# Cross-attention and FP4 FFN block: the second probability transpose moved forward in the sync queue, and the weight coding moved behind the fills

### What is the reference?

```python
def fp4_quant_dequant(x):                      # blocks of 16 along the last dim
    xb = x.reshape(shape[:-1] + (shape[-1] // 16, 16))
    scale = jnp.maximum(jnp.max(jnp.abs(xb), -1, keepdims=True) / 6.0, 1e-12)
    idx = jnp.searchsorted(_MID, jnp.abs(xb / scale))
    return (_GRID[idx] * jnp.sign(xb) * scale).reshape(shape)

# attention: q from layernorm(x), k and v from ctx (77 x 512), d_k = 32
scores = jnp.where(mask, einsum('bhqd,bhkd->bhqk', q, k) / sqrt(32), -1e9)
attn = einsum('bhqk,bhkd->bhqd', softmax(scores), v)
x = x + attn.reshape(...) @ Wo.T + bo
# FFN: inner width 1408
xq = fp4_quant_dequant(layernorm(x))
h = silu(xq @ fp4(w_gate).T) * (xq @ fp4(w_up).T)
x = x + fp4_quant_dequant(h) @ fp4(w_down).T
```

### What was edited?

Two orders change, and no instruction is added or taken away. In the sync engine's step the transpose of the second half of the probabilities is issued directly behind the first half, ahead of the three other transposes. In the preparation, ScalarE's two coding passes over a block of `w_down` rows come after the four attention fills between "quant" and "round", no longer one behind the first fill and one behind the second.

```diff
@@ sync engine, def step(n, j, values=None, keys=None)
                 if n is not None:
                     probabilities(n, 0)
+                    if values is not None:
+                        after(v_loaded, V_LOADS * (values + 1))
+                    probabilities(n, 1)
                 if a is not None:
                     xq_transposed(a)
                 if b is not None:
                     o_transposed(b)
                 if d is not None:
                     h_transposed(d)
-                if n is not None:
-                    if values is not None:
-                        after(v_loaded, V_LOADS * (values + 1))
-                    probabilities(n, 1)
@@ scalar engine, preparation
             scan(0)
             n = 0
-            uncoded = []
             for kind, what in plan:
                 if kind == "quant":
-                    uncoded = [(half, HALF, 2 * what + half + 1) for half in range(2)]
                     continue
                 if kind == "round":
+                    for half in range(2):
+                        weight_code(half, HALF, 2 * what + half + 1)
                     continue
                 ps = bank[n % 8]
                 act.wait_ge(prep_ps, n + 1)
...
                 ins.then_inc(prep_hi, 1)
-                if uncoded:
-                    weight_code(*uncoded.pop(0))
                 if n in scan_after:
                     scan(scan_after[n])
                 n += 1
```

### Where does the old version spend its time?

How to read it: one execution, slowest core, us unless ns; L and a number is a source line. 1 busy time by engine, 2 the same in 40 slices (tenths; PEclk the granted TensorE clock), 3 DMA queues, 4 the chain that set the end, 5 groups by cost and what they waited for, 6 DMA issues and landing times.

```text
span 1688.1 us, 43867 instructions
## 1 busy us (share of the span) xinstructions
PE 1464.2 (87%) x15235; PEld 939.1 (56%) x15300; DVE 1484.9 (88%) x2436; ACT 1262.4 (75%) x2415; POOL 391.9 (23%) x635
## 2 busy tenths in 40 slices
PE   4555799999999999999999999999999999999686
PEld 3343456665556655565555665556665556655443
DVE  5798699999999999999999999999999999999765
ACT  4666677788777887778877788777788777887531
POOL 4233221212212222222222122221212212122120
PEclk8776899999999999999999999999999999999889
DMA  7545587777777777776777777777777777777623
GB/s 263 181 128 117 120 162 169 164 160 178 165 177 160 162 176 170 163 161 161 175 177 171 157 161 166 174 174 155 167 168 178 170 163 160 160 178 161 139 74 95
DMA packets 718018, 272.71 MB, mean 162 GB/s; under 512 B 667578, under 2 KB 669526, under 8 KB 717982
## 3 DMA queue, kind: packets, MB, share of 16 engines
q1 hardware_dynamic: 716814, 272.06, 70.0%
q10 hardware_dynamic: 1168, 0.20, 0.1%
HBM read 73.75 MB, written 34.86 MB: 64 GB/s over the span
## 4 chain that ended last, share of the span: by engine, by line
DVE 37%; ACT 34%; issue 18%; PE 4%; DMA 3%; another core or an unknown queue 1%; DVEq 1%; ACTq 1%; SPq 1%; POOL 0%; POOLq 0%
ACT probs L1149 12%; DVE h_room L1497 7%; DVE h_sc L1461 6%; ACT h_room L1215 5%; ACT p_h L1172 5%; ACT L1149 5%; DVE h_room L1650 4%; ACT silu_g L1143 3%; DVE h_sc L1493 3%; DVE q_room L1630 3%; DVE x_sc L1461 3%; ACT q_room L1207 3%; DVE ln_stats L1614 2%; PE psum L777 2%; PE psum L851 1%
## 5 line engine op out<-in xcount | busy, mean ns | idle before, releaser
L851 PE MATMUL psum<-wguT,t_room 128*128 128x352 f16 x4096 | 648.8, 315 | 93.4 <-DMA t_room<-halves 77.1
L851 PEld LDWEIGHTS psum<-wguT,t_room 128*128 128x128 f16 x4096 | 393.0, 98 | 318.3 <-issue 85.8
L777 PE MATMUL psum<-wdT,ph_room 128*128 128x512 f16 x1408 | 317.6, 382 | 8.4 <-DVE io_room L1687 4.2
L1149 ACT ACTIVATE probs<-psum,neg_max 128x77 f32<-128x77 f32 x1024 | 234.0, 349 | 5.2 <-DVE neg_max L1656 4.5
L777 PEld LDWEIGHTS psum<-wdT,ph_room 128*128 128x128 f16 x1408 | 138.4, 98 | 177.1 <-issue 9.0
L686 POOL TENSOR_TENSOR io_room<-io_room,bo_all 128x512 f32<-128x512 f32 x64 | 82.5, 1289 | 595.7 <-DVE h_room L1650 568.6
L777 PE MATMUL psum<-t_room,wqT 128*128 128x128 bf16 x3072 | 198.6, 221 | 0.0
L777 PEld LDWEIGHTS psum<-t_room,wqT 128*128 128x128 bf16 x3072 | 188.1, 99 | 3.1
L777 PE MATMUL psum<-woT,t_room 128*128 128x512 bf16 x704 | 167.9, 388 | 12.1 <-issue 10.1
L1065 ACT ACTIVATE h_code<-h_room 128x1408 f16<-128x1408 bf16 (+2 forms) x94 | 107.9, 1152 | 68.2 <-DVE h_room L1497 68.0
L1143 ACT ACTIVATE silu_g<-psum,w_back 128x352 f32<-128x352 f32 x256 | 139.4, 544 | 23.4 <-PE psum L851 22.6
(11 more groups left out here) (135 smaller groups left out, 2292.9 us busy)
## 6 DMA issues: line engine op xcount, KB each, us to landing
io_room<-in_x_dram SPq DMA_DIRECT2D x128, 256.0 KB, 2.9
x_scratch<-x_new SPq DMA_DIRECT2D x64, 256.0 KB, 2.2
x_cur<-x_scratch SPq DMA_DIRECT2D x64, 256.0 KB, 2.7
out_dram<-io_room SPq DMA_DIRECT2D x64, 256.0 KB, 2.0
t_room<-halves SPq DMA_TRANSPOSE x192, 3.4
raw<-in_L_ffn_w_down_dram SPq DMA_DIRECT2D x4, 704.0 KB, 5.8
raw<-in_L_ffn_w_gate_dram SPq DMA_DIRECT2D x11, 256.0 KB, 2.6
raw<-in_L_ffn_w_up_dram SPq DMA_DIRECT2D x11, 256.0 KB, 2.9
```

Of the source, the lines that this page charges most:

```text
L777: ins = pe.matmul(dst, left(i), right(j), start=first and n == 0, stop=last and n == len(terms) - 1)
L851: ins = pe.matmul(ps[:, 0:CW], left[:, i, kc, :], wguT[:, which, j, kc, cols], start=(kc == 0 and i == HI), stop=(kc == KC - 1 and i == LO))
L1149: ins = act.activation(probs[:, h, 0:KEYS], score_ps[:, r, g, :], ACT.Exp, bias=neg_max[:, h:h + 1])
```

### What were the times without the change?

| | |
|---|---|
| time, median of 3 runs | 1689.06 us (1688.43 to 1689.86) |
| profiled execution, own time / span | 1689.86 us / 1688.1 us |
| PE busy | 1464.2 us, 87% |
| DVE busy | 1484.9 us, 88% |
| ACT busy | 1262.4 us, 75% |
| POOL busy | 391.9 us, 23% |
| mean granted TensorE clock | 0.963 |
| DMA queue q1, share of 16 engines | 70.0% |
| chain that ended last | DVE 37%, ACT 34%, issue 18%, PE 4%, DMA 3% |
| PE L851 idle for the DMA into `t_room` | 77.1 us |

### What was predicted before the run?

The prediction took a VectorE and ScalarE chain of about 23.3 us a step as the bound, with TensorE nearly full. It summed +16 us (sync queue) and -2 us (preparation) to +14 us: 1703 us, range 1686 to 1722.

### Faster or slower?

The kernel now needs 2.5% more time.

The changed kernel took 1730.13 us (median of 4 runs, 1726.54 to 1735.21) against 1688.74 us (1687.4 to 1689.86): ratio 1.0248, 95% interval 1.0218 to 1.0277, slower. The profiled execution took 1724.17 us with a span of 1722.4 us, 34.3 us over the span before; the medians lie 41.4 us apart.

A forecast was written before the change was run, and what follows sets the result against it.

The forecast's parts named there:

- What bounds the step before: Steady step of about 23.3 us: chain over VectorE and ScalarE, TensorE nearly full with one real stop of 1.28 us.
- The slack: Steady step: 0.24 us to spare at the scores and 0.6 us at the third gate/up chunk, together 0.8 us.
- The delay of the FFN input: Sync queue, steady step: FFN input's transpose issued about 0.9 us later, landing 0.9 to 1.2 us later; about 16 us in all.
- The preparation: Weight preparation: ScalarE no longer waits to code between fills, VectorE waits less; perhaps 2 us gained over four rounds.
- The earlier probabilities win nothing: Steady step: having the second probability transpose earlier gains nothing, since its matmuls come half a step later.
- The strongest way to the other side: Sync queue: moved transpose uses idle time, slack holds all delay, only preparation's 2 to 4 us gain left: 1686 us; faster 0.13.

### Why was the prediction wrong?

The forecast was 1703 us (1686 to 1722), slower; the kernel took 1730.13 against 1688.74 us, ratio 1.0248 (1.0218 to 1.0277). The forecast added two terms to 1689 us: +16 us because the FFN input's transpose is held in the sync queue, and -2 us in the preparation. The direction and the mechanism of the first were right, its size was half of the real one, and three smaller terms were wrong or missing.

The main cause of the loss is that the sync engine's queue runs in order, and a transpose that holds it for 1.92 us now stands ahead of the FFN input's transpose, which is on the way to TensorE. That closes a loop of about 23.9 us a step, where the old chain took 23.33 us, and the longer of the two sets the step: the 59 steps from tile 4 to tile 63 took 39.2 us more. Against 1688.27 us, the kernel took 1727.86 us with the queue's order changed alone, 1688.85 us with the preparation's part alone, 1698.5 us with the moved transpose behind the FFN input's, and 1690.65 us with only half of it ahead.

- **What bounds the step before** (the forecast: a VectorE and ScalarE chain, TensorE nearly full): right. The chain was DVE 37% and ACT 34%.
- **The slack** (the forecast: TensorE can start 0.24 us later before the scores and 0.6 us later before the third SiLU without delaying anything, 0.8 us in all): right. From the start of the first gate/up chunk to the third SiLU it takes 16.95 us before (from 801.36 to 818.31) and 16.17 us after (from 819.51 to 835.68), so 0.8 us were taken up.
- **The delay of the FFN input** (the forecast: its transpose is issued 0.9 us later and lands 0.9 to 1.2 us later): the step that failed, by its size. Counted from the end of the last probability copy, the FFN input's transpose was issued 1.20 us behind it in the kernel before (819.98 to 821.18) and 2.33 us behind it in the changed one (813.41 to 815.74): +1.13 us. The forecast had the queue free 2.1 us after the copy, which allows 0.2 us beside the 1.91 us of the transpose; the trace has 0.16 us from the copy to the issue and 0.25 us from one transpose to the next, 0.4 us together. The time from issue to matmul rose from 3.44 to 3.77 us: +0.33 us. So the delay was 1.46 us where the forecast's 16 us rest on about 1.1 us (0.8 us of slack and 0.27 us left over). Above a slack of 0.8 us that error of 0.4 us doubles what is left: 0.61 us in the step shown and 0.55 us on average, 0.55 x 59 = 32 us instead of 16.
- **Batch boundaries** (the forecast left them out, without a reason): +6.9 us. Four loads of values stand ahead of both probability transposes in the step at a boundary, and the second transpose also waits until they have landed. The FFN input's transpose is held longer; at the first two boundaries TensorE idles for 3.60 and 3.76 us, and the first gate/up chunk takes 4.24 instead of 2.56 us, at a granted clock of 0.55 at the first. The diff shows the wait for the loads moving ahead of the FFN input; the forecast read only the ordinary step.
- **The preparation** (the forecast: -2 us, from shorter waits of VectorE between its fills): no gain. With this part alone the ratio is 1.0002 (0.999 to 1.0013), and the 0.7 us by which the first stretch is longer in the profiled execution is within the 2 us by which it varies between kernels with the old preparation. The waits between the fills did shrink, but the coding passes also went behind a scan that waits 6.52 us for a load; that this is what cancelled the gain is not shown.
- **"The earlier probabilities win nothing"**: true in the steady state, wrong at the end. The last tile's weighted values waited 11.37 us for them before and 3.98 us after, and the stretch behind the last scores is 5.5 us shorter in the profiled executions, part of which can be the granted clock: with the transpose where it was, the same stretch took 114.4 us in one execution and 110.4 us in another, at a clock of 0.83 and 1.00 in 20 us of it.
- **The strongest way to the other side** (the slack holds the whole delay, 1686 us): it did not come about, as the delay was 0.6 us above the slack. It needs a shorter hold: with an 8-block transpose ahead, which holds the queue for 1.25 us, in place of the 16-block one the kernel took 1690.65 us, which is nearly that case.

The terms are those of one profiled execution of each kernel: 32.3 + 6.9 + 0.7 - 5.5 = 34.4 of the 34.3 us between the spans. The medians lie 41.4 us apart; the other 7 us are not in these terms. The timed runs of the changed kernel are longer than the profiled one, and the longer the lower their mean granted clock (spans: 1722.4 us at 0.964, 1724.7 at 0.963, 1726.3 at 0.961, 1730.4 at 0.959, 1733.4 at 0.957). The kernel before moves by 7 us over 0.962 to 0.967. That fits a loop that now holds 16.1 us of TensorE in each step; that the clock falls in more steps of the longer runs was not traced.

That the loop runs through the engines' order, and not only through the time for which the queue is held, is shown by swapping two ScalarE copies: with the sync queue as in the change, the preparation as before, and the last probability copy ahead of the high half of the FFN input, the kernel took 1698.75 us. Leaving out half of the down projection, meant to show TensorE's part, gave 1810.68 us at a mean granted clock of 0.886. Its chain goes round the down projection by VectorE, GpSimd and ScalarE, on a path that is by estimate only some 0.3 us shorter, and its first gate/up chunks mostly ran at the lower clock. So TensorE's part in the loop rests on the chain of waits of the changed kernel (PE 58%), and no run shows it by shortening TensorE's work.

By the Trainium skill, "DMA: Bandwidth & Descriptors", in the section "Anatomy of one DMA — SWDGE (gpsimd) path", the DMA engines do not wait on semaphores, the issuing sequencer does so before it dispatches. The trace agrees for these transposes, which the sync engine issues: the last probability copy ends at 813.41, the sync queue's semaphore waits pass from 813.43 on, and its transpose is issued at 813.57; the FFN input is ready at 814.13, the queue is through with that transpose at 815.49, and the FFN input's own waits and issue, at 815.74, come only then.

### What carries over to other kernels?

An in-order issue queue is an engine: a transfer moved forward keeps everything behind it from starting until its own input is ready and its whole hold and the hand-offs are over (here 0.16 + 1.92 + 0.25 us behind the copy), even if the queue stood idle just before. Write down the loop that the move closes, with the hand-offs, set it against the chain that binds now, and where the two are within a microsecond widen the range, since the difference of two near numbers multiplied by the steps is the answer. Look at the steps that are not ordinary, batch boundaries and the last tile, and at how long TensorE would idle there: if the granted clock falls behind the wait, the wait is paid twice. And before taking work off an engine on the loop, look for the next path beside it: it may be only a fraction of a microsecond shorter.

### What did the runs show of the hardware?

- A DMA transpose from SBUF to SBUF holds its queue by its size. In the changed kernel the medians are 1.25 us for 8 blocks of 128 x 128 (1.23 to 2.16), 1.88 us for 16 (1.60 to 3.60) and 2.96 us for 22 (2.75 to 3.91). Between the probability transpose and the FFN input's 0.25 us pass.
- TensorE's granted clock after an idle time in these kernels: it stayed at 1.00 behind the wait of 2.26 us of the ordinary step, and was 0.55 and 0.50 behind waits of 3.60 and 3.40 us, where 16 matmuls took 4.24 and 4.87 instead of 2.56 us. The length of the wait alone does not decide it: behind 2.33 us the clock was 0.61 and they took 4.13 us (with half of the transpose ahead, at a boundary), and behind 3.82 us it was 1.00 and they took 2.56 us (with the shorter down projection). The Trainium skill, "TensorE: Matmul & The Clock Gate", in the section "Part 1: The HAM clock gate", has the throttled clock as the default state, which activity releases; with the shorter down projection the trace agrees, with 0.50 from 805 to 810 us behind the idle time, 0.92 in the next 5 us and 1.00 from 815 us on.
- Less TensorE work can make a kernel slower: with the down projection halved, some 2.4 us of work a step less, the kernel took 1810.68 us, 83 us more than the 1727.86 us of the kernel with it whole, and the gate/up matmuls were busy for 764.1 instead of 653.3 us.
